# Graph and expert layer: the first product on the raw x, with a centred W1, between the steps of the first blocks

## What was changed

x goes to TensorE as loaded. W1 has the mean of its columns over the 512 inputs taken off once, so the mean of a row of x drops out. The product then lacks only the division by the row's deviation: b1 is added as diagonal(deviation) x b1 by a product, and the eviction multiplies by 1/deviation and rectifies. The ten tiles stand in slots: two between the fixed steps of block 0, one in block 1, one behind each of blocks 0 to 6. Steps have other sizes, blocks 0 and 1 have two and one fixed steps ahead of their loop, the accumulators of the aggregation are opened by its first product rather than by products with zeros, and from block 8 a block is closed by the first product of the aggregation. Column sums stand four blocks later; W1 is loaded ahead of the second pair of x tiles.

```diff
-    STEPS = ((4, (4, 4, 4, 4)), (9, (4, 4, 4)), (18, (4, 4)), (30, (3, 3)), (NW, (3, 2)))
+    STEPS = ((1, (4, 4, 4, 4)), (2, (3, 3, 3, 3)), (4, (4, 4, 4, 4)), (6, (4, 4, 4)), (9, (4, 3, 3)), (18, (4, 4)),
+             (30, (3, 3)), (NW, (3, 2)))
+    FIXED = ((1, 2), (2, 1), (NW, 0))
...
+        NORM_AT = {0: 2, 1: 4, 2: 5, 3: 6}
+        STD_AT = {0: 0, 2: 1, 3: 2, 4: 3, 5: 4}
+        RSTD_AT = {1: 0, 3: 1, 4: 2, 5: 3, 6: 4}
+        LAST_SLOT = {2: 0, 4: 1, 5: 2, 6: 3, 7: 4, 8: 5, 9: 6}
...
 # ScalarE
+            def spread(i):
+                act.wait_ge(ln1_std, i // 2 + 1)
+                if i >= 2:
+                    act.wait_ge(r_done, i - 1)
+                nc.scalar.activation(std_diag[i % 2][:, :], ident[0:R, 0:R], ACT.Copy, scale=std1[:, i:i + 1]).then_inc(std_spread, 1)
...
+            def rectified(i):
+                act.wait_ge(r_done, i + 1)
+                act.wait_ge(ln1_rstd, i // 2 + 1)
+                nc.scalar.activation(r_sb[:, i, :], r_bank[i % 2], ACT.Relu, scale=rstd1[:, i:i + 1]).then_inc(r_ready, 1)
...
+            for k in range(SLOTS):
+                if k in STD_AT:
+                    deviations(STD_AT[k])
+                spread(k)
+                if k > 0:
+                    rectified(k - 1)
+                if k + XTS < TILES:
+                    turned(k + XTS)
+                if k in LAST_SLOT:
+                    block_out(LAST_SLOT[k])
...
 # VectorE
-                nc.vector.tensor_scalar(xn[i % 2][:, :], x_sb[:, i, :], mv1[:, i, 0:1], rstd1[:, i:i + 1],
-                                        ALU.subtract, ALU.mult).then_inc(xn_ready, 1)
...
+                nc.vector.scalar_tensor_tensor(out=w1_sb[:, :, :], in0=mean_bank.unsqueeze(1).broadcast_to([128, KD, C]),
+                                               scalar=-1.0 / D, in1=w1_sb[:, :, :], op0=ALU.mult, op1=ALU.add).then_inc(w1_ready, 1)
...
+                for f in range(fixed_of(w), 0, -1):
+                    one_step(word % WORD, f * sum(parts))
+                    step_done()
+                    first_norm(NORM_AT[w] - f)
...
-                if w >= 2 * WPT + 2 and (w - 2) % WPT == 0:
-                    column_sum((w - 2) // WPT - 1)
+                if w in NORM_AT:
+                    first_norm(NORM_AT[w])
+                if w >= 3 * WPT + 1 and (w - 1) % WPT == 0:
+                    column_sum((w - 1) // WPT - 2)
+            column_sum(TILES - 2)
...
 # TensorE
+            turn_x(0)
             pe.wait_ge(wcols_ready, 3)
...
-            for k in range(5):
-                z = nc.tensor.matmul(ps_g[:, k * BANK:(k + 1) * BANK], zeros[0:1, 0:128], zeros[0:1, :],
-                                     start=True, stop=False, skip_group_check=True)
...
+            for k in range(KD):
+                mean = nc.tensor.matmul(mean_bank, ones[:, :], w1_sb[:, k, :], start=(k == 0), stop=(k == KD - 1))
...
                 for k in range(KD):
-                    nc.tensor.matmul(ps_a[0:R, 0:C], xn_t[:, k, :], w1_sb[:, k, :], start=(k == 0), stop=False)
-                nc.tensor.matmul(ps_a[0:R, 0:C], ones[0:1, 0:R], b1_sb[:, :], start=False, stop=True).then_inc(r_done, 1)
+                    nc.tensor.matmul(r_bank[i % 2], x_t[i % XTS][:, k, :], w1_sb[:, k, :], start=(k == 0), stop=False)
+                pe.wait_ge(std_spread, i + 1)
+                nc.tensor.matmul(r_bank[i % 2], std_diag[i % 2][:, :], b1_all[:, :], start=False, stop=True).then_inc(r_done, 1)
...
+                for f in range(fixed_of(w)):
+                    one_step()
+                    next_slot()
...
                 count(w)
-                if TURN_AT <= w < TURN_AT + 2 * TILES and (w - TURN_AT) % 2 == 0:
-                    turn_xn((w - TURN_AT) // 2)
-                if TURN_AT < w < TURN_AT + 2 * TILES and (w - TURN_AT) % 2 == 1:
-                    hidden((w - TURN_AT) // 2)
-                if w >= WPT + LAG:
+                if w < WPT + LAG:
+                    nc.tensor.matmul(ps_w[w % 2][:, 0:2], zeros[0:1, 0:128], zeros[0:1, 0:2], start=False, stop=True,
+                                     skip_group_check=True).then_inc(win_done, 1)
+                    next_slot()
+                else:
                     piece = (w - WPT - LAG) % WPT
-                    aggregate((w - WPT - LAG) // WPT, piece, piece + 1 if piece < WPT - 1 else len(cuts))
+                    aggregate((w - WPT - LAG) // WPT, piece, piece + 1 if piece < WPT - 1 else len(cuts), closes=w)
```

More of the change, by code:

```diff
@@ L65, in gnn_moe @@
     assert D == BANK and ROWS <= 128 and CH <= BANK and KC * SW <= 5 * BANK
-    assert (CH + PADS + 1) * REC < WORD and CH * REC * (WORD + 1) + (PADS + 1) * REC * WORD < 2 ** 24
+    assert (CH + PADS + 1) * REC * WORD < 2 ** 24 and (CH + PADS + 1) * REC < WORD and KC * SW <= 5 * BANK
     with ExitStack() as ctx:
@@ L100, in gnn_moe @@
         step_inv = sb("step_inv", [NW, 1])
+        first_end = sb("first_end", [NW, 1])
         step_half = sb("step_half", [NW, 1])
@@ L110, in gnn_moe @@
         w1_sb = sb("w1_sb", [128, KD, C])
-        b1_sb = sb("b1_sb", [1, C])
+        b1_all = sb("b1_all", [R, C])
+        std_diag = [sb(f"std_diag{i}", [R, R]) for i in range(2)]
         w2_sb = sb("w2_sb", [128, KC, D])
@@ L151, in gnn_moe @@
         xn = [sb(f"xn{i}", [R, D]) for i in range(2)]
-        xn_t = sb("xn_t", [128, KD, R])
+        XTS = 4
+        x_t = [sb(f"x_t{i}", [128, KD, R]) for i in range(XTS)]
         r_sb = sb("r_sb", [R, TILES, C])
@@ L206, in gnn_moe @@
         ln1_stats, ln1_mv, ln1_std, ln1_rstd = sem("ln1_stats"), sem("ln1_mv"), sem("ln1_std"), sem("ln1_rstd")
-        xn_ready, xn_turned, xn_t_ready = sem("xn_ready"), sem("xn_turned"), sem("xn_t_ready")
+        w1_mean, w1_ready, std_spread = sem("w1_mean"), sem("w1_ready"), sem("std_spread")
+        first_ready = sem("first_ready")
+        x_turned, x_t_ready = sem("x_turned"), sem("x_t_ready")
         r_done, r_ready = sem("r_done"), sem("r_ready")
@@ L229, in gnn_moe @@
         bias_added, out_sent = sem("bias_added"), sem("out_sent")
+        ln1_warm = sem("ln1_warm")
         CONSTS = 7
-        TURN_AT = 2
+        SLOTS = TILES
+        NORM_AT = {0: 2, 1: 4, 2: 5, 3: 6}
+        STD_AT = {0: 0, 2: 1, 3: 2, 4: 3, 5: 4}
+        RSTD_AT = {1: 0, 3: 1, 4: 2, 5: 3, 6: 4}
+        LAST_SLOT = {2: 0, 4: 1, 5: 2, 6: 3, 7: 4, 8: 5, 9: 6}
+        turn_bank = [ps_g[:, (3 + k) * BANK:(4 + k) * BANK] for k in range(2)]
+        r_bank = [ps_g[0:R, (1 + k) * BANK:(1 + k) * BANK + C] for k in range(2)]
+        mean_bank = ps_g[:, 2 * BANK:2 * BANK + C]
         G_PARTS = ((0, 1), (1, 5), (5, TILES))
@@ L238, in parts_of, with fixed_of @@
             return next(parts for end, parts in STEPS if w < end)
+        def fixed_of(w):
+            return next(n for end, n in FIXED if w < end)
         def hot_at(w, p):
@@ L300, in _ @@
                     load_expert(1)
-            sp.wait_ge(g_done, TILES + 1)
+            sp.wait_ge(g_done, TILES)
             sp.wait_ge(deg_done, 1)
@@ L345, in _ @@
             nc.gpsimd.memset(keys[:, CH * REC:(CH + PADS) * REC], -1).then_inc(lo_ready, 1)
+            nc.gpsimd.memset(first_end[:, :], float(CH)).then_inc(first_ready, 1)
+            nc.gpsimd.memset(step_col[:, :], float(sum(STEPS[-1][1]))).then_inc(step_base, 1)
+            for n in range(len(STEPS) - 1, 0, -1):
+                pool.wait_ge(step_base, len(STEPS) - n)
+                nc.gpsimd.affine_select(out=step_col[:, :], in_=step_col[:, :], compare_op=ALU.is_ge,
+                                        fill=float(sum(STEPS[n - 1][1])), base=-STEPS[n - 1][0], pattern=[[0, 1]],
+                                        channel_multiplier=1).then_inc(step_base, 1)
+                if len(STEPS) - len(FIXED) < n:
+                    m = n - len(STEPS) + len(FIXED)
+                    pool.wait_ge(first_ready, len(FIXED) - m)
+                    nc.gpsimd.affine_select(out=first_end[:, :], in_=first_end[:, :], compare_op=ALU.is_ge,
+                                            fill=float(CH + FIXED[m - 1][1] * sum(parts_of(FIXED[m - 1][0] - 1))),
+                                            base=-FIXED[m - 1][0], pattern=[[0, 1]], channel_multiplier=1).then_inc(first_ready, 1)
             nc.gpsimd.memset(zeros[:, :], 0.0).then_inc(self_ready, 1)
@@ L359, in _ @@
             act.dma_start(x_sb[112:R, :, :], x.rearrange("(t p) d -> p t d", p=R)[112:R, :, :]).then_inc(x_rest, 16)
+            act.wait_ge(const_ready, 2)
+            nc.scalar.activation(std1[:, 0:1], eps[0:R, :], ACT.Sqrt).then_inc(ln1_warm, 1)
             act.wait_ge(lo_ready, 5)
@@ L369, in positions, with deviations, turned, block_out @@
                                      bias=win_base[:, w:w + 1], scale=1.0).then_inc(pos_ready, 1)
+            def deviations(j):
+                act.wait_ge(ln1_mv, 2 * j + 2)
+                nc.scalar.activation(std1[:, 2 * j:2 * j + 2], mv1[:, 2 * j:2 * j + 2, 1], ACT.Sqrt, bias=eps[0:R, :],
```

(158 more changed lines are left out.)

49 lines of the change are left out of this document (10 added, 39 removed).

## The program it belongs to

```python
edge_index = jnp.stack([src, dst])
x = x + gnn(layernorm(x), edge_index, W1, b1, W2, b2)
x = x + ffn(layernorm(x))          # softmax gate less a threshold, 8 experts

def layernorm(x, eps=1e-5):
    return (x - mean(x)) / sqrt(var(x) + eps)

def gnn(x, edge_index, W1, b1, W2, b2):
    h = relu(x @ W1 + b1) @ W2 + b2
    row, col = edge_index
    return h + segment_sum(h[col], row, num_segments=1250)
```

## Baseline

| | before |
|---|---|
| time, median of 3 runs (lowest, highest) | 423.86 us (422.43, 424.24) |
| the profiled execution: its time, its span | 422.29 us, 420.5 us |
| TensorE matmul busy | 391.4 us, 93% of the span |
| VectorE busy | 293.0 us, 70% |
| ScalarE busy | 102.1 us, 24% |
| mean granted TensorE clock | 0.976 |
| first comparison of block 0 | 15.86 us after the span's start |
| last eviction of a block | 165.7 us |

### Its profile

How to read it: one execution, slowest core, us unless ns; L and a number is a source line. 1 busy time by engine, 2 the same in 40 slices (tenths; PEclk the granted TensorE clock), 3 DMA queues, 4 the chain that set the end, 5 groups by cost and what they waited for, 6 DMA issues and landing times.

```text
span 420.5 us, 6007 instructions
## 1 busy us (share of the span) xinstructions
PE 391.4 (93%) x1943; PEld 244.1 (58%) x1943; DVE 293.0 (70%) x446; ACT 102.1 (24%) x176; POOL 5.1 (1%) x27
## 2 busy tenths in 40 slices
PE   1946999999998999999799999999999999999996
PEld 0423676666664556446566666666666666666663
DVE  4799997855646886698459666575665757657653
ACT  4621253434446551245430101001010010100000
POOL 4000000000000000000000000000000000000000
PEclk9986899999999999999699999999999999999999
DMA  8500013214133222062001103030030300000133
GB/s 185 139 13 12 25 36 106 45 36 137 36 94 137 63 68 71 25 175 104 0 2 36 66 0 100 2 100 1 0 100 0 100 0 0 0 0 0 50 97 97
DMA packets 16680, 23.75 MB, mean 56 GB/s; under 512 B 2792, under 2 KB 9555, under 8 KB 16532
## 3 DMA queue, kind: packets, MB, share of 16 engines
q1 hardware_dynamic: 16254, 22.93, 18.4%
q10 hardware_dynamic: 403, 0.53, 0.6%
HBM read 14.65 MB, written 2.56 MB: 41 GB/s over the span
## 4 chain that ended last, share of the span: by engine, by line
PE 82%; DVE 9%; DMA 3%; issue 3%; DVEq 2%; ACT 1%; ACTq 0%
PE ps_g L869 17%; PE ps_g L871 17%; PE ps_g L870 17%; PE ps_g L777 9%; PE ps_w L799 8%; PE ps_a L765 5%; DVE split L564 3%; PE ps_g L833 2%; DMA late<-counts 2%; DVE x_sb L608 1%; PE ps_a L766 1%; DVE stats L523 1%; DMA dst_i<-in_dst_dram 1%; PE ps_a L756 1%; PE ps_w L792 1%
## 5 line engine op out<-in xcount | busy, mean ns | idle before, releaser
L869 PE MATMUL ps_g<-we_hi,split 128*125 128x512 f16 x320 | 122.4, 383 | 0.0
L870 PE MATMUL ps_g<-we_lo,split 128*125 128x512 f16 x320 | 122.1, 382 | 0.0
L871 PE MATMUL ps_g<-we_hi,split 128*125 128x512 f16 x320 | 122.1, 381 | 0.0
L564 DVE TENSOR_TENSOR split<-places,keys 125x1536 f16<-125x1536 int16 (+2 forms) x125 | 94.4, 820 | 7.6 <-PE ps_w L799 4.2
L682 DVE SCALAR_TENSOR_TENSOR x_sb<-ps_g,weight_s,x_sb 125x512 f32<-125x512 f32 x80 | 60.0, 750 | 56.2 <-PE ps_g L871 56.1
L799 PE MATMUL ps_w<-split 125*128 125x250 f16 x416 | 61.0, 290 | 11.6 <-DVE split L564 11.6
L687 DVE SCALAR_TENSOR_TENSOR x_sb<-late,weight,x_sb 125x512 f32<-125x512 f32 x80 | 60.0, 750 | 9.5 <-DVE x_sb L682 5.5
L799 PEld LDWEIGHTS ps_w<-split 125*128 125x128 f16 x416 | 40.1, 102 | 34.2 <-DVE split L564 21.6
L869 PEld LDWEIGHTS ps_g<-we_hi,split 128*125 128x125 f16 x320 | 44.1, 138 | 25.9 <-issue 0.6
L871 PEld LDWEIGHTS ps_g<-we_hi,split 128*125 128x125 f16 x320 | 44.0, 137 | 25.8 <-issue 0.8
L870 PEld LDWEIGHTS ps_g<-we_lo,split 128*125 128x125 f16 x320 | 44.1, 138 | 25.5 <-issue 0.6
(11 more groups left out here) (126 smaller groups left out, 198.0 us busy)
## 6 DMA issues: line engine op xcount, KB each, us to landing
stage<-in_L_ffn_W_exp_dram SPq DMA_DIRECT2D x8, 1024.0 KB, 5.2
late<-counts SPq DMA_DIRECT2D x50, 122.1 KB
x_sb<-in_x_dram SPq DMA_DIRECT2D x5, 448.0 KB, 9.3
out_dram<-x_sb SPq DMA_DIRECT2D x10, 224.0 KB
late<-in_L_ffn_b_exp_dram SPq DMA_DIRECT2D x1, 2000.0 KB
w_sb<-in_L_gnn_W_dram SPq DMA_DIRECT2D x2, 512.0 KB, 8.2
x_sb<-in_x_dram ACTq DMA_DIRECT2D x1, 260.0 KB
out_dram<-x_sb ACTq DMA_DIRECT2D x10, 26.0 KB
```

Source lines behind the costliest of these rows:

```text
L564: nc.vector.tensor_tensor(hot[hot_at(w, p)][:, 0:n, :].rearrange("p c (k x j) -> p (c k) x j", k=SEGS, j=2), places[w % WPT][:, 0:n, :].re ...
L869: nc.tensor.matmul(bank, xhi[:, k, tokens[i]], hi_w, start=(k == 0), stop=False)
L870: nc.tensor.matmul(bank, xhi[:, k, tokens[i]], lo_w, start=False, stop=False)
L871: mm = nc.tensor.matmul(bank, xlo[:, k, tokens[i]], hi_w, start=False, stop=(k == KD - 1))
```

## A guess before measuring

VectorE was taken to pace the kernel from 21 to about 50 us, TensorE from 60 us. Savings of 12, 4.6, 1.5 and 1 us were summed to 19 us, giving 404.5 us, likely between 398 and 412.

## Timing with the edit

The kernel now needs 5.8% less time.

| | before | after |
|---|---|---|
| time, median (lowest, highest) | 423.14 us of 4 runs (422.15, 424.24) | 398.56 us of 4 runs (397.86, 398.66) |
| ratio, 95% interval | | 0.9415 (0.9392 to 0.9438) |
| the profiled execution: its time, its span | 422.29 us, 420.5 us | 397.86 us, 396.1 us |
| first comparison of block 0 | 15.86 us | 16.03 us |
| start of block 8 on TensorE, tiles of r done | 64.09 us, three | 65.30 us, ten |

A forecast was written before the change was run, and what follows sets the result against it.

The forecast's parts named there:

- Five tiles ride in VectorE's time, five cost: Blocks 0 and 1: VectorE paces, five tiles fill TensorE's idle time; from block 2 TensorE limits, with five tiles left.
- 12 us come back in front: Blocks 0 and 1: 13.6 us of TensorE idle time and lower-clock loss, of which 12 us were expected back.
- The late column sums are worth 1 us: Block stage: VectorE loses the normalising and the early column sums, which keeps it under TensorE later; counted as 1 us.
- The closing product costs 0.11 us a block, 4.6 us: The closing product goes from 42 blocks; it held TensorE 0.11 us each, 4.6 us.
- Behind the block stage nothing changes: The whole gain falls before 170 us, where the block stage ends; behind that nothing changes.
- The way to the other side, ScalarE's fixed order in ten slots: TensorE and VectorE wait on ScalarE at ten slots, 2.3 us each, plus 3 us: 430 us; slower: 0.03.
- the smaller steps in blocks 1 and 6 to 8: Smaller steps in blocks 1 and 6 to 8 drop 14 chunk products, about 1.5 us.

## Looking back

### Why the prediction was right in direction and range, and short by 6 us

The forecast was 404.5 us, 398 to 412; the kernel took 398.56 us, at the lower edge. The main cause of the 24.6 us: the first product of the ten tiles left the blocks where TensorE sets the pace and went, half of it free, into the blocks where VectorE does, and the column sums moved back four blocks, so that VectorE could follow the faster TensorE. Neither does it alone: by the ratios everything but the late sums gave 5.4 us (417.55 us, ratio 0.9873 of 423, interval 0.9836 to 0.991), the late sums alone 1.8 us (421.63 us, ratio 0.9958, 0.9927 to 0.9989), both together 24.7 us (ratio 0.9415).

Step by step:

- **Five tiles ride in VectorE's time, five cost.** Right. With the product left out for the tiles in blocks 0 and 1 the time stayed (398.28 us); left out for the five behind blocks 2 to 6 it fell by 7.1 us (391.5 us), of 9.6 us of TensorE work. The transposes and b1 stayed in both.
- **12 us come back in front.** Too low. Block 8 starts 1.2 us later with seven tiles more done; at 3.0 us a tile that is 21.0 - 1.2 = 19.8 us taken in (the smaller steps of these blocks and the dropped products with zeros in it). The reading of the rows failed: I took TensorE's busy time in the stretches from 21 us on, 5.72 us of 11 and 8.56 of 13, for work, and left out what lies ahead of 21 us. This is the timeline of TensorE in block 0 of the kernel before:

```profile
16.88 5.91 PE L799 MATMUL ps_w<-split 125*128 125x250 f16 x28 [0.32 <-DVE split L564]
```

  28 products are shown busy without a break for 5.91 us, where products that wait for nothing start 0.107 us apart (ten take 1.07 us in the changed kernel's chain) and need 3.0 us; they came in fours, one four per comparison of 0.87 us. Half of this "busy" time was waiting. At 0.107 us each, the spacing at full clock, about 8.7 of the 24 us from 21 to 45 us were work (81 products), so 15.3 us were free where I counted 13.6, and 2.5 of the 4.9 us ahead of 21 us were free as well. The runs fit this, by an estimate: five tiles free at 3.0 us each are 15.0 us; leaving out the product of the last five started block 8 only 6.3 us earlier, so 3.3 of its 9.6 us were free there too; the smaller steps drop 14 counting products, 12 of them ahead of block 8, 1.3 us. That makes 19.6 of the 19.8 us. The Trainium skill, "Perfetto Trace Analysis", section "Identifying the Most-Contended Engine", says that matmul busy time is not a good measure of how close TensorE is to its limit, because pipelined instructions look smaller in the trace. This trace agrees that the measure is poor, but its error goes the other way: 5.91 us are shown where 3.0 are needed.
- **The late column sums are worth 1 us.** This is the step that failed. I priced them by the kernel before, where it was nearly right. In the changed kernel, with them back early, the time is 19 us higher (417.55 us). VectorE waits there 31.9 us for transfers ahead of nine sums, hardly more than the 28.9 us before, but from 60 to 170 us TensorE now runs dry behind it for 18.5 us, against 1.3 us in the kernel before, as no tile of the first product is left to fill the gap. The gain in front and this step overlap: most of what the sum put down for the moved product is only had if the sums wait no longer.
- **The closing product costs 0.11 us a block, 4.6 us.** Too low per block, and about right in total for another reason. A block with the aggregation behind it is 0.24 us shorter on average (five blocks, 43 to 48, take 7.76 us against 8.94); 0.1 us of this is the product itself. With a product with zeros put back behind every block the kernel took 401.34 us, 2.8 us more by the medians and 4.0 us by the ratios, which is too coarse to tell from 4.6: in the traces 6.1 us at the start of block 49, less 2.9 us regained behind it.
- **Behind the block stage nothing changes.** Wrong by 2.6 us: the lead falls from 27.0 us to 24.4. With shorter blocks the last tile's counts land 1.63 us after TensorE is ready, against 0.54, and behind this wait the granted clock averages 0.66 over 5 us, so that eight products take 4.42 us instead of 2.73. With the aggregation one block later wait and fall are gone in the trace (0.63 us, 2.73 us); the median was 395.67 us, of executions from 394.02 to 397.93. The wait alone does not decide about the clock: without the first five tiles' product it was 1.65 us, and the eight products took 2.73 us.
- **The way to the other side, ScalarE's fixed order in ten slots,** did not come. TensorE waited 0.3 us for a diagonal, once, and block 0's first comparison began 0.17 us later.

That the time fell inside the range is in part luck. The late sums were priced at 1 us; without this seemingly small part the rest of the change takes 417.55 us, outside the range. The terms of a sum that share a wait cannot be checked one by one against the total, so how the 17.5 us (24.7 - 5.4 - 1.8) that only both parts together bring divide between front and sums has no answer. What can be said are four times: 423.14 us before, 421.63 with the late sums alone, 417.55 with everything else alone, 398.56 with both. Neither the moved product without the other parts nor the smaller steps in blocks 1 and 6 to 8, priced at 1.5 us, was tried alone. The terms themselves add up to 19.1 us, which from 423.86 gives 404.8 us and not 404.5; that matters little.

### What to carry to other kernels

An idle time that costs nothing on one engine is often paid by spare work on another: before you take that work away, list the waits that it covers, and see whether the same change moves them. Price a part of a change in the kernel as it will be, not only as it is; two parts worth 5.4 and 1.8 us alone were worth 24.7 us together. When a stage in front gets faster, look at the first wait behind it for a transfer: its latency has not shrunk (the last transfer of counts took 3.34 us before and 3.37 after), and on TensorE a wait of 1.6 us was paid a second time in the clock in three of four traces.

### What the runs showed of the hardware

A product of two columns with zeros, which closed each block, costs more than its own place. Between the counting products in f16 and the aggregation in f32 it takes 0.10 us, and without it the f32 product starts 0.53 us after the first counting product of the block instead of 0.73, and the next block starts 0.87 us after that instead of 0.97. A weight load of the f32 product (0.196 us on average) that the short product in front of it cannot hide would explain it; this was only argued, no run separates it.

The clock can fall behind a short wait. In all eight traces TensorE waits for the last tile's counts, then runs four products of the aggregation, twenty of one column and eight of the aggregation. After waits of 0.45, 0.54, 0.63 and 1.01 us the granted clock stayed at 1.00 over the next stretch. After 1.63 us (the changed kernel, and the same with the column sums early) and 1.65 us (without the last five tiles' product) it averaged 0.66 over 5 us, and the eight products took 4.42 us instead of 2.73. But in the run without the first five tiles' product it stayed at 1.00 after 1.65 us too, so the length of the wait alone does not decide; what else does is open. The Trainium skill, "TensorE: Matmul & The Clock Gate", section "What's actually happening", describes a clock gate with two states, 1.2 and 2.4 GHz, set by how busy TensorE has been recently. The mean of 0.66, between half and full speed, and falls behind only the longest waits agree with it.
